# Layer of a graph network with experts: the second part's rows share the first part's last tiles, and the joined stage runs its moments two chunks ahead

**Trace summary.** How to read it: one execution, slowest core, us unless ns; L and a number is a source line. 1 busy time by engine, 2 the same in 40 slices (tenths; PEclk the granted TensorE clock), 3 DMA queues, 4 the chain that set the end, 5 groups by cost and what they waited for, 6 DMA issues and landing times. The chain is left out here.

```text
span 4528.8 us, 75623 instructions
## 1 busy us (share of the span) xinstructions
PE 3409.4 (75%) x20283; PEld 2601.3 (57%) x20283; DVE 2923.3 (65%) x7496; ACT 1428.4 (32%) x4439; POOL 2800.5 (62%) x2543
## 2 busy tenths in 40 slices
PE   7677776347777777777657877777777599999985
PEld 6455554244445444444435665666666489999875
DVE  8899998765655555555545555555555755555666
ACT  2455554441111111111002222222222355555442
POOL 0488888426666666666666666666666056556553
PEclk9678787558888888888878898988888799999998
DMA  2111111763333333333334444444447412222455
GB/s 75 17 3 3 3 3 3 250 223 112 111 111 110 109 110 109 110 110 110 107 91 121 132 128 130 132 127 129 128 133 115 121 58 69 68 68 69 166 192 204
DMA packets 285822, 472.50 MB, mean 104 GB/s; under 512 B 95011, under 2 KB 180778, under 8 KB 285743
## 3 DMA queue, kind: packets, MB, share of 16 engines
q0 software_dynamic: 140544, 273.69, 23.9%
q1 hardware_dynamic: 138047, 193.90, 12.6%
q10 hardware_dynamic: 7154, 3.99, 0.3%
HBM read 350.11 MB, written 123.70 MB: 105 GB/s over the span
## 5 line engine op out<-in xcount | busy, mean ns | idle before, releaser
L1621 POOL DMA_INDIRECT rows<-table,idx x1664 | 1675.6, 1007 | 815.6 <-issue 514.5
L1904 DVE TENSOR_TENSOR acc<-acc,ps_seg 128x256 f32 x1664 | 696.9, 419 | 959.8 <-remote 776.0
L2069 PE MATMUL ps_seg<-rows,pick 128*128 128x256 f32 x3328 | 998.4, 428 | 287.9 <-DVE acc L1904 191.9
L2069 PEld LDWEIGHTS ps_seg<-rows,pick 128*128 128x128 f32 x3328 | 655.0, 211 | 531.4 <-issue 426.6
L771 POOL DMA_INDIRECT records<-sort_rec,sort_addr x280 | 529.0, 1889 | 259.8 <-DVE sort_rec L874 157.2
L1746 DVE TENSOR_SCALAR pick<-iota_row,loc,ewt 128x128 f32<-128x128 f32 x1680 | 529.4, 365 | 8.0 <-issue 2.2
L2509 POOL DMA_INDIRECT y_rows<-arena,idx x212 | 277.3, 1308 | 287.2 <-DVE arena L2556 179.9
L2641 PE MATMUL ps_h<-arena,up_now 128*128 128x128 f32 x3392 | 426.7, 280 | 0.0
L2641 PEld LDWEIGHTS ps_h<-arena,up_now 128*128 128x128 f32 x3392 | 406.7, 196 | 2.3 <-issue 0.2
L2625 PE MATMUL ps_y<-down_now,arena 128*128 128x256 f32 x1696 | 402.3, 380 | 0.0
L926 PE MATMUL ps_out<-acc 128*128 128x240 bf16 x1568 | 280.0, 363 | 143.7 <-DVE acc L860 143.5
(11 more groups left out here) (385 smaller groups left out, 5120.8 us busy)
## 6 DMA issues: line engine op xcount, KB each, us to landing
rows<-table,idx POOLq DMA_INDIRECT x1664
acc<-y_rows SPq DMA_DIRECT2D x28, 640.0 KB
xn<-xn_dram SPq DMA_DIRECT2D x100, 128.0 KB
table<-acc SPq DMA_DIRECT2D x98, 128.0 KB
xT_dram<-xT SPq DMA_DIRECT2D x98, 128.0 KB
xn<-xT_dram SPq DMA_DIRECT2D x49, 256.0 KB
skip<-skip_dram SPq DMA_DIRECT2D x49, 256.0 KB
x_rows<-acc SPq DMA_DIRECT2D x49, 256.0 KB
```

The source lines that it names most:

```text
L1621: pool.indirect_dma_start(out=rows[:, t, :], out_offset=None, in_=k.table, in_offset=bass.IndirectOffsetOnAxis(idx[:, h, t:t + 1], 0), bou ...
L1904: dve.tensor_tensor(here, here, sums(u), ALU.add).then_inc(added[u], 1)
L2069: last = pe.matmul(sums(t), pick[:, h, t, :], rows[:, t, :], start=True, stop=True)
```

**Starting point.**

| what | us |
|---|---|
| median of 3 runs | 4530.26 |
| lowest, highest | 4525.61, 4534.15 |
| the profiled execution's own time | 4530.6 |
| its span in the trace | 4528.8 |
| busy: TensorE, VectorE, GpSimd, ScalarE | 3409.4, 2923.3, 2800.5, 1428.4 |
| granted TensorE clock, mean | 0.845 |

**Reference program.**

```python
x = 12500 x 256; edges: src, dst, edge_weight, 200000 of them
xn = layernorm(x)
x = x + gcn(xn, edges) + mix(xn)          # weighted neighbour sums with 1/sqrt(degree) on both sides; linear attention
z = layernorm(x)
x = x + ffn(layernorm-ed z):              # 8 experts, the 2 best of each row
    logits = zn @ Wr + br;  w = softmax(top2(logits))
    y = sum over the row's 2 experts e of  w_e * (gelu(zn @ W1[e] + b1[e]) @ W2[e] + b2[e])
```

**Modification.** Router: an expert's pairs of the second part first fill up the last tile of its pairs of the first part, and only what is beyond that goes to new tiles, so 204 tiles suffice where 212 were laid out. Its compare of the second part spans all tiles. Experts: the first part's results go back in 10 chunks of 7 blocks, not 14 of 5, and the buffers for the second part's results, which lie behind them, are three in place of five. Joined stage: the moments run two chunks ahead of the normalising, the scaling stands ahead of it and is nearly all ScalarE's, which from the ninth group on also issues the stores of the table. Padding records get source row p on lane p, where all had row 0. The diff, cut:

```diff
@@ -78,13 +78,13 @@
 SLOT_BITS = 14
 SLOT_ROWS = 1 << SLOT_BITS
 SKIPPED = 1 << 17
-X_TILES = -(-(BLOCKS * TOP + GROUPS - 1) // X_UNROLL) * X_UNROLL
+X_TILES = -(-(BLOCKS * TOP + N_EXPERTS - 1) // X_UNROLL) * X_UNROLL
 X_TRIPS = X_TILES // X_UNROLL
 UP = DC * HIDDEN + HC
 DOWN = HC * D + D
 PLACE_CHUNK = 14
 assert all(n % PLACE_CHUNK == 0 for n in PARTS)
-BACK = 5
+BACK = 7
 TAIL = 4
 BACK_CHUNKS, TAIL_CHUNKS = PARTS[0] // BACK, PARTS[1] // TAIL
...
-    LEAD = 5
+    LEAD = 3
+    ACT_STORES = 8
     HEAD = 2
     X_AHEAD = 9
...
-        act_share = lambda j: range(READY[j], READY[j] + len(ready(j)) * 3 // 4)
+        act_share = lambda j: range(READY[j], READY[j] + (len(ready(j)) if j + 1 < TRIPS else len(ready(j)) // 2))
         dve_share = lambda j: range(act_share(j).stop, READY[j + 1])
...
-                        sp.wait_ge(two_done, 2)
+                        sp.wait_ge(spread_done, 2)
                     if b.stop > BLOCKS - 2 * TRIPS:
...
                 def put_table(j):
-                    at = k.naturals(sp, READY[j], len(ready(j)))
+                    by_sp = ready(j) if j < ACT_STORES else dve_share(j)
+                    if not by_sp:
+                        return
+                    at = k.naturals(sp, by_sp.start, len(by_sp))
                     sp.wait_ge(act_scaled, act_total(j))
                     sp.wait_ge(dve_scaled, dve_total(j))
-                    for u, n in enumerate(ready(j)):
+                    for u, n in enumerate(by_sp):
                         sp.dma_start(table_blocks[:, bass.ds(at[u], 1), :], k.acc[:, n:n + 1, :]).then_inc(table_out, 16)
 
                 for c in range(EARLY_CHUNKS, EARLY_CHUNKS + 2):
...
 
+                def spread():
+
+                    pool.wait_ge(unturned, len(turns))
+                    pool.wait_ge(two_done, 2)
+                    pool.wait_ge(const_done, 2)
+                    pool.tensor_scalar(high_i, k.recs[:, 0:TILES, 1], 0.0, tile_col[:, 0:1], ALU.is_equal, ALU.mult).then_inc(spread_done, 1)
+
                 for c in range(LEAD):
                     skipped(c)
+                spread()
                 for c in range(LEAD, NORMS + 6):
                     if (c - LEAD) % 2 == 0 and (c - LEAD) // 2 < TRIPS:
...
                     normalised(c)
+                deviations(HEAD)
                 for n, (w, g) in enumerate(turns):
...
-                deviations(HEAD)
+                normalised(HEAD)
                 act.wait_ge(rest_done, 2)
                 piece(1, rest)
-                normalised(HEAD)
+                deviations(LEAD)
                 act.wait_ge(rest_done, 4)
                 piece(2, rest2)
-                for c in range(HEAD + 1, LEAD):
-                    deviations(c)
-                    normalised(c)
-                deviations(LEAD)
+                deviations(LEAD + 1)
 
                 def keep_sums(j):
                     act.wait_ge(gathered, j + 1)
...
                         act.activation(k.acc[:, n, :], k.acc[:, n, :], ACT.Copy, scale=k.dinv[:, n:n + 1]).then_inc(act_scaled, 1)
+                    if j >= ACT_STORES:
+                        at = k.naturals(act, READY[j], len(act_share(j)))
+                        act.wait_ge(act_scaled, act_total(j))
+                        for u, n in enumerate(act_share(j)):
+                            act.dma_start(table_blocks[:, bass.ds(at[u], 1), :], k.acc[:, n:n + 1, :]).then_inc(table_out, 16)
 
                 for g in range(GROUPS_T + 6):
                     c = g + LEAD
-                    if c + 1 < NORMS:
-                        deviations(c + 1)
+                    if c + 2 < NORMS:
+                        deviations(c + 2)
                     if g >= 3 and g % 2 == 1 and (g - 3) // 2 < TRIPS:
                         keep_sums((g - 3) // 2)
                     if g >= 5 and g % 2 == 1 and (g - 5) // 2 < TRIPS:
                         roots((g - 5) // 2)
+                    if g >= 6 and g % 2 == 0 and (g - 6) // 2 < TRIPS:
+                        scaled((g - 6) // 2)
                     if c < NORMS:
                         normalised(c)
-                    if g >= 6 and g % 2 == 0 and (g - 6) // 2 < TRIPS:
-                        scaled((g - 6) // 2)
 
             @block.vector
...
                 inverses(1)
-                for c in range(HEAD, LEAD):
-                    moments(c)
+                moments(HEAD)
+                inverses(HEAD)
                 for n, g in enumerate(range(0, TRIPS, 4)):
...
                 rests(0, ew, rest)
-                inverses(HEAD)
+                moments(LEAD)
                 rests(1, rest, rest2)
-                moments(LEAD)
-                for c in range(HEAD + 1, LEAD):
-                    inverses(c)
+                moments(LEAD + 1)
+                inverses(LEAD)
                 dve.wait_ge(two_done, 2)
                 dve.wait_ge(piece_done, 6)
...
                     c = g + LEAD
-                    if c + 1 < NORMS:
-                        moments(c + 1)
+                    if c + 2 < NORMS:
+                        moments(c + 2)
                     if g < GROUPS_T:
                         one_hots(g)
+                    if g == 1:
+                        dve.wait_ge(spread_done, 1)
+                        dve.tensor_tensor(k.recs[:, 0:TILES, 0], k.recs[:, 0:TILES, 0], high_i, ALU.max).then_inc(spread_done, 1)
                     if 1 <= g <= GROUPS_T:
                         keep(g - 1)
-                    if c < NORMS:
-                        inverses(c)
+                    if c + 1 < NORMS:
+                        inverses(c + 1)
                     if g >= 4 and g % 2 == 0 and (g - 4) // 2 < TRIPS:
                         degrees((g - 4) // 2)
...
         FEW = 7
-        SPANS = ((0, FIRST_TILES + FIRST_TILES % 2), (PARTS[0] * TOP, X_TILES))
+        SPANS = ((0, FIRST_TILES + FIRST_TILES % 2), (0, X_TILES))
         widest = max(end - start for start, end in SPANS)
...
         entry2, lane2, tile2 = (lent(2 * TOP * BLOCKS).rearrange("p (n two) -> p n two", two=2) for _ in range(3))
+        later = N_EXPERTS * TOP * PARTS[1]
+        over = free[:, taken[0]:taken[0] + later].rearrange("p (e i) -> p e i", e=N_EXPERTS)
...
                 dve.wait_ge(prefix_done, 1)
-                after_last(dve.tensor_scalar(total_i[:, :], ps_n[:, GROUPS:2 * GROUPS], float(P - 1), None, ALU.add))
+                E = N_EXPERTS
+                early, late = ps_n[:, GROUPS:GROUPS + E], ps_n[:, GROUPS + E:2 * GROUPS]
+                after_last(dve.tensor_scalar(total_i[:, 0:E], early, float(P - 1), None, ALU.add))
+                after_last(dve.tensor_tensor(total_i[:, E:], total_i[:, 0:E], late, ALU.add))
                 after_last(dve.tensor_scalar(tiles_i[:, :], total_i[:, :], 7, None, ALU.arith_shift_right))
                 after_last(dve.tensor_copy(tiles[:, :], tiles_i[:, :]))
+                after_last(dve.tensor_tensor(tiles[:, E:], tiles[:, E:], tiles[:, 0:E], ALU.subtract))
                 after_last(dve.tensor_tensor_scan(tile_end[:, :], k.ones[:, 0:GROUPS], tiles[:, :], 0.0, ALU.mult, ALU.add))
                 after_last(dve.tensor_tensor(tile_start[:, :], tile_end[:, :], tiles[:, :], ALU.subtract))
                 dve.wait_ge(routed, 5)
                 for h in range(2):
                     dve.tensor_scalar(begun[:, h, :], tile_start[:, 1:], tile_of[:, h:h + 1], 0.0, ALU.is_le, ALU.add,
                                       accum_out=tile_e[:, h:h + 1]).then_inc(tile_counted, 1)
-                after_last(dve.scalar_tensor_tensor(out=base[:, :], in0=tile_start[:, :], scalar=float(P),
-                                                    in1=ps_n[:, 0:GROUPS], op0=ALU.mult, op1=ALU.add))
+                for f in halves:
+                    after_last(dve.scalar_tensor_tensor(out=base[:, f * E:(f + 1) * E], in0=tile_start[:, 0:E], scalar=float(P),
+                                                        in1=ps_n[:, f * E:(f + 1) * E], op0=ALU.mult, op1=ALU.add))
+                after_last(dve.tensor_tensor(base[:, E:], base[:, E:], early, ALU.add))
+                after_last(dve.tensor_scalar(limit[:, :], tile_end[:, 0:E], float(P), None, ALU.mult))
+                after_last(dve.scalar_tensor_tensor(out=beyond[:, :], in0=tile_start[:, E:], scalar=float(P), in1=limit[:, :],
+                                                    op0=ALU.mult, op1=ALU.subtract))
 
                 for f in halves:
                     after_last(dve.tensor_tensor(of_part(count, f), of_part(count, f), by_group(base, f), ALU.add))
+                after_last(dve.tensor_tensor(over, of_part(count, 1), by_group(limit, 0)[:, :, 0:TOP * PARTS[1]], ALU.is_gt))
+                after_last(dve.tensor_tensor(over, over, by_group(beyond, 0)[:, :, 0:TOP * PARTS[1]], ALU.mult))
+                after_last(dve.tensor_tensor(of_part(count, 1), of_part(count, 1), over, ALU.add))
```

(13 more changed lines are left out.)

**Forecast.** The prediction took TensorE to set the experts' pace except in the last 56 tiles, beside the reading back, with the router alone on the path; -8 + 3 + 7 - 6 - 3 = -7 us gave 4523 us, range 4488 to 4546.

**After the run.** Change in run time: -0.85%.

The kernel after takes 4494.92 us (4490.51 to 4500.26, 10 runs) where the kernel before takes 4532.11 beside it: ratio 0.9915, 95% interval 0.99 to 0.9929, 37 us less. Forecast were 7 us less.

A forecast was written before the change was run, and what follows sets the result against it.

The forecast's parts named there:

- Eight tiles at TensorE's pace, 30 us: Experts' loop: eight tiles fewer save 8 x 3.73 = 30 us where TensorE sets the pace.
- The trips of 7 blocks give 22 of the 30 us back: Experts beside the reading back: 10 longer trips take 212 to 224 us for 40 tiles, leaving -8 us for the experts.
- one round that sets the trip: Reading back of first part's results: each buffer is stored and loaded again within a trip, 18.8 us for four tiles.
- the forecast for tiles and chunks together: Experts: 30 + 218 - 256 = -8 us from eight fewer tiles and 10 trips of 7 blocks.
- The byte share: Reading back: the part of a trip that grows with its bytes; with a fixed share, 22.7 to 24.2 us a trip.
- The router, +7: Router, alone on the path: eight wider compares, 415 ns to about 895, and some nine small vector operations cost +7 us.
- The joined stage, -6 for the transfers at its end: Joined stage's end, 181 GB/s at DMA share 0.56: earlier moments and table stores from two queues fill it, -6 us.
- The padding's source rows, -3, a guess: Padding records of the edges' gather: spreading their source rows saves 3 us, a guess.
- Three tail buffers, +3: End of the experts: three tail buffers in place of five add 3 us, a guess.

**Why the prediction had the direction and a fifth of the size.**

The kernel became 0.9915 of its time (0.99 to 0.9929), 37 us less, and 0.9939 in a later measurement, 29 us less; forecast were 7 us less, 4523 us in a range from 4488 to 4546, so the measured 4494.92 lies near the range's fast end. The main cause is the eight tiles: on another chip the new kernel with 212 tiles laid out took as long as the kernel before (ratio 1.0006), and there TensorE's experts, from the first to the last product, lasted 833.0 us in place of the 798.8 of a kernel with 204, 34 us for eight tiles. The parts are: tiles -34, chunks of 7 blocks +7, joined stage with its padding -15, all three on that chip, and router +7 from the first pair of traces, together -35. The whole measured 29 to 37, so they are good to some 6 us. The forecast's terms that missed all missed towards too small a gain, so none hid another.

**Eight tiles at TensorE's pace, 30 us: right, and a little small.** Measured 34, from one trace each, and two traces of the kernel after differ by 11 us in this stage; the ratios of the whole times, 1.0006 with 212 tiles and 0.9939 with 204, give 30 across chips.

**The trips of 7 blocks give 22 of the 30 us back: the step that failed.** A trip is four tiles, beside which one chunk of the first part's results is read back. The prediction took a store and a load of a buffer as one round that sets the trip, and let its time grow with the bytes, from 18.8 us to between 22.7 and 24.2. The adds show trips of 18.2 us before and 19.0 after, 17.8 in a second trace of the kernel after. With the tiles held at 212 the trips took 16.9 us with 5 blocks and 18.4 with 7 (236.6 us for 14 and 183.8 for 10), and chunks of 7 cost 7 us in all, not 22. In the first pair of traces the experts' products came to 34.8 us less, where the forecast for tiles and chunks together was 8. The sign of the term was right, the size was three times too large. The byte share was the error: two fifths more bytes lengthened a trip by no more than 1.5 us, not by the 3.9 to 5.4 forecast. And the round did not set the trip: in no trace did the first part's adds stand idle for a load for more than 0.3 us, while SyncE, which stores and loads, waited for the adds in 13 waits, 172.9 us in all, in the kernel before. What lengthened the trips was for the most part TensorE's wait for its own gathers, 34.5 of the 53 us that the 212 tiles there took beyond 3.734 us each.

**What the reading back does cost.** Read back together with the gathers, a gather lands late: 6.72 us of the chain at 4286.70, where the experts' first was 2.86. TensorE then stands, here for 3.6 us, and its granted clock falls: 0.77 from 4290 to 4305, a mixture of the levels 2.4 and 1.2 GHz, and a tile's sixteen matmuls behind the wait took 3.41 us, not 1.79. In a single run that read back the rows of x alone, which leaves out half of the bytes, 26.6 of the 37 us lost over TensorE's pace came back, beside the kernel with the old joined stage on the same chip. The waits for gathers fell from 20.6 us to 3.0, and the granted clock was 1.00 over the whole reading back, where it was 0.96. The Trainium skill's page "DMA: Bandwidth & Descriptors" says in "Queues, rings and completion order" that each DMA engine takes its queues in turn, a packet of one before the next. By that a gather shares the engines with the chunks rather than passing them; the late gathers agree with it (6.72 us beside a chunk, 2.86 without), while no run here shows the turns themselves. How the cost divides between the bytes and the number of loads stays open, since that run changed both. A fixed delay per chunk as the main cost is excluded, since 14 chunks were faster than 10.

**The router, +7: right.** The compare of all tiles took 905 ns, forecast were 895, and from the router's first instruction on GpSimd to the experts' first gather it was 82.6 us before and 89.3 after.

**The joined stage, -6 for the transfers at its end: right in size and place.** The first gather started 5.8 us earlier. The stage begins faster, 276 GB/s in place of 246 between 800 and 840 us, but from 800 to 960 us both kernels moved 266 GB/s; the last 11 MB took 54.3 us (204 GB/s) in place of 60.1 (186). So the end is quicker, if far from full, and which of the changes of order did it is not shown. That the earlier start reaches the end in full is not shown on every chip: in the first pair of traces the gathers that begin 5.8 us earlier end only 1.9 us earlier; on the chip of the run with 212 tiles, with the old joined stage put back, they end as much later as they begin (7.2 and 7.1 us). There the experts began 14.5 us later with the old stage: about 7 for the order and 7.6 for the wait behind the last gather, which the padding sets.

**The padding's source rows, -3, a guess: half of what it is.** With padding on row 0 again, and nothing else changed, the kernel took 4508.82 us beside 4502.20. It could have been read from the trace before: between 3440 and 3520 us the DMA share was 0.96 at 106 GB/s, so the engines were full with few bytes. The 213 thousand lanes of 1664 tiles hold 200 thousand edges, and all other lanes read one row of the table. After the change the share there was 0.38 at 119 GB/s, and the stage behind the last gather begins some 7 us sooner.

**Three tail buffers, +3: right.** 43.2 us from the last product to the end became 45.7, with a second wait of 6.91 us for results in the chain.

**What to carry to other kernels.**

Cost a transfer that runs beside the bottleneck engine by what it adds to that engine's measured pace (here 2.5 to 4.8 us a trip of 15), not by a round of its own with bytes over bandwidth, and look in the trace whether anything waits for that round. Where work of a fixed pace is dropped, take its full price first, and ask for measured evidence before letting another stage give it back. A stretch with a high DMA share and a low rate in GB/s is a finding by itself: look at which addresses are read there.

**What the runs showed of the hardware.**

Lanes that all gather the same row of 1 KB kept the DMA engines busy without moving more: share 0.89 at 104 GB/s with the padding on row 0, 0.42 at 124 GB/s with it spread over 128 rows, in one stretch of two kernels that differ in that number alone. The span from the last gather to the next stage was 47.3 and 37.9 us. The kernel before took 4487.66 us on one chip and 4531.35 on another, 1% apart, more than several of the parts measured here.
